# x and a0 written as transposes under the sums, pooled sums on VectorE, Gram-Schmidt's addition on GpSimd, and other orders

### What is the reference?

```python
def L0(x, condition):        # one of three MLPs per sample, or none
    out = where(c == 0, mlp_nr(x), where(c == 1, mlp_tsr(x), where(c == 2, mlp_sr(x), 0)))
    return layernorm(x + out)

def L1(x, domain_id):        # adapter 128 -> 32 -> expert 32x32 of the sample -> 128
    hidden = gelu(x @ down_W.T + down_b)
    hidden = expert(hidden, domain_id) + domain_emb[idx]
    return layernorm(hidden @ up_W.T + up_b + x)

def L2(x, gate_score):       # causal attention (16 heads of 8), then a feed-forward of 512
    h = layernorm(x)
    x1 = x + attention(h) @ Wo + bo
    x2 = x1 + gelu(layernorm(x1) @ W1 + b1) @ W2 + b2
    return x + gate_score * (x2 - x)

def L3(x, safety_score):
    U_o, V_o = gram_schmidt(U), gram_schmidt(V)      # 32 columns, one after the other
    basis = U_o @ V_o.T
    h1 = relu(x.mean(axis=1) @ gate_w1.T + gate_b1)  # pooled over the 32 tokens
    strength = sigmoid(h1 @ gate_w2.T + gate_b2) * sigmoid(safety_score)
    return x + strength * ((x @ basis) @ basis.T[:, :32] @ resp_w.T + resp_b + safety_bias)
```

### Which lines change?

TensorE: where x enters the bank of layer 0 and a0 that of layer 1, the product with the identity becomes a transpose (`is_transpose=True`) that starts the bank, and the biases are added after it instead of before. The pooled sums of the first half are no longer four matmuls and a copy but one VectorE reduction over the transposed output `oF`; those of the second half stay. GpSimd adds Gram-Schmidt's eps to the root that it has just taken, which VectorE did. The orders of calls of all four engines change; four filler matmuls more are among them. The tanh of the safety scores and small set-up operations (`modulation`, `first_gelu`, `zero_vbd`, `value_ones`) keep their work and move.

```diff
@@ L0_skip
                 for c in range(Q):
+                    mm(B1[:, c * P:(c + 1) * P], xF[:, (t * Q + c) * P:(t * Q + c + 1) * P],
+                       ident[:], start=(c == 0), stop=False, is_transpose=True,
+                       skip_group_check=True)
+                for c in range(Q):
                     mm(B1[:, c * P:(c + 1) * P], chosen[:, (t * Q + c) * P:(t * Q + c + 1) * P],
-                       bias_r[0:9, :], start=(c == 0), stop=False, skip_group_check=True)
-                for c in range(Q):
-                    mm(B1[:, c * P:(c + 1) * P], xF[:, (t * Q + c) * P:(t * Q + c + 1) * P],
-                       ident[:], start=False, stop=False, skip_group_check=True)
+                       bias_r[0:9, :], start=False, stop=False, skip_group_check=True)
@@ L1_skip
-                bias(G, UP_B)
+                pe.wait_ge(ld["ident"], 16)
                 pe.wait_ge(s["aF_ready"], t + 1)
                 for c in range(Q):
                     mm(G[:, c * P:(c + 1) * P], aF[t][:, c * P:(c + 1) * P], ident[:],
-                       start=False, stop=False, skip_group_check=True)
+                       start=(c == 0), stop=False, is_transpose=True, skip_group_check=True)
+                bias(G, UP_B, 0, Q, False)
@@ pool_sum, gate_hidden
-                pe.wait_ge(s["o_ready"], Q if t == 0 else Q + c + 1)
+                pe.wait_ge(s["o_ready"], Q + c + 1)
...
                 pe.wait_ge(s["pooled"], t + 1)
+                pe.wait_ge(s["o_ready"], Q)
@@ GpSimd, gs_root
                     .then_inc(s["gs_root"], 1)
+                pool.wait_ge(s["gs_root"], i + 1)
+                nc.gpsimd.tensor_tensor(gsu[:, i:i + 1], gss[:, i:i + 1], gs_eps[:, i:i + 1], ALU.add)\
+                    .then_inc(s["gs_den"], 1)
@@ VectorE
-            def gs_den(i):
-
-                one = slice(i, i + 1)
-                dve.wait_ge(s["gs_root"], i + 1)
-                v.tensor_tensor(gsu[:, one], gss[:, one], gs_eps[:, one], ALU.add)\
-                    .then_inc(s["gs_den"], 1)
...
             def evac_pool(t):
-                dve.wait_ge(s["pool_pre"], t + 1)
-                v.tensor_copy(pool_s[t][:], G[:, 0:HB]).then_inc(s["pooled"], 1)
+                if t == 0:
+                    dve.wait_ge(s["oF_ready"], 1)
+                    v.tensor_reduce(pool_s[t][:], view(oF[t], 0, [(S, HB), (1, S)]), AX.X, ALU.add)\
+                        .then_inc(s["pooled"], 1)
+                else:
+                    dve.wait_ge(s["pool_pre"], 1)
+                    v.tensor_copy(pool_s[t][:], G[:, 0:HB]).then_inc(s["pooled"], 1)
@@ order of GpSimd, start
             gs_root(0)
+            gs_root(1)
+            gs_root(2)
             zero_vbd(0, 0)
             zero_vbd(0, 1)
             zero_vbd(0, 2)
             zero_vbd(0, 3)
-            value_ones(0)
-            gs_root(1)
-            gs_root(2)
             gs_root(3)
@@ order of ScalarE, attention
             exps(0, 2)
+            exps(0, 3)
             evac_q(1)
             split_q(1, 2)
             split_q(1, 3)
-            exps(0, 3)
+            modulation()
             evac_v(1)
@@ order of TensorE, attention
             queries(0, ("z_ready", 2))
+            values(0, ("a1_tmp", 8))
+            fill(S_[2])
+            causal(0, 3, ("h_ready", 8))
             keys(0)
-            values(0, ("a1_tmp", 8))
+            fill(S_[2])
+            fill(S_[2])
+            causal(0, 0, ("hid_ready", 2))
             causal(0, 1, ("hid2_ready", 2))
-            causal(0, 0, ("hid_ready", 2))
-            causal(0, 3, ("h_ready", 8))
...
             subtract(1, 0)
             subtract(1, 1)
+            ff_bias(0, 0)
+            to_F("f", 0, 0, ("cF_ready", 1))
             subtract(1, 2)
+            to_F("f", 0, 1)
             keep_warm(S_[0], 1, ("ex_ready", 5))
             keep_warm(S_[0], 1, ("ex_ready", 5))
             subtract(1, 3)
             context(1, 0, ("ctx_ready", 4))
             context(1, 1)
-            to_F("f", 0, 0, ("cF_ready", 1))
-            to_F("f", 0, 1)
@@ order of TensorE, end
             ff_out(1, 0, 0)
             ff_out(1, 1, 0)
-            pool_sum(0, 0)
-            pool_sum(0, 1)
-            pool_sum(0, 2)
-            pool_sum(0, 3)
-            ff_out(1, 0, 1)
+            ff_out(1, 2, 0)
+            ff_out(1, 3, 0)
+            gate_hidden(0)
             ff_out(1, 1, 1)
+            gs_basis()
             ff_out(1, 2, 1)
-            gate_hidden(0)
-            ff_out(1, 2, 0)
...
```

More of the change, by code:

```diff
@@ L611, in _ @@
             keep_warm(S_[0], 4)
+            keep_warm(S_[0], 1)
             gs_gram()
             keep_warm(S_[0], 1)
-            keep_warm(S_[0], 1)
             L0_first(0, 0)
+            turn_biases()
             L0_first(0, 1)
             L0_first(0, 2)
-            turn_biases()
             L0_first(0, 3)
@@ L621, in _ @@
             L0_skip(0)
+            pick_experts()
             L0_third(0, 0, 2)
-            pick_experts()
             L0_third(0, 2, 4)
@@ L633, in _ @@
             L0_skip(1)
-            L1_down(0, ("h_ready", 5))
             L0_third(1, 0, 2)
             L0_third(1, 2, 4)
+            L1_down(0, ("h_ready", 5))
             L0_third_sr(1)
+            L1_skip(0, ("gs_w", 2))
             L1_expert(0, ("h_ready", 6))
-            L1_skip(0, ("gs_w", 2))
+            fill(G)
             L1_up(0)
-            causal(0, 2, ("h_ready", 7))
-            fill(S_[2])
-            fill(S_[2])
             to_F("a", 1, 0, ("aF_ready", 1))
             to_F("a", 1, 1)
-            fill(S_[2])
-            fill(S_[2])
+            causal(0, 2, ("h_ready", 7))
             fill(S_[2])
@@ L668, in _ @@
             to_F("h", 1, 0, ("hF_ready", 1))
+            to_F("h", 1, 1)
             subtract(0, 0)
-            to_F("h", 1, 1)
             subtract(0, 1)
+            keys(1, ("k_ready", 1))
             subtract(0, 2)
+            subtract(0, 3)
+            values(1, ("v_ready", 1))
             queries(1, ("q_ready", 1))
-            values(1, ("v_ready", 1))
-            keys(1, ("k_ready", 1))
             causal(1, 2, ("ex_ready", 3))
-            subtract(0, 3)
-            causal(1, 0, ("ex_ready", 1))
+            fill(S_[2])
+            fill(S_[2])
             fill(S_[2])
@@ L683, in _ @@
             context(0, 3)
+            causal(1, 1, ("ex_ready", 2))
             causal(1, 3, ("ex_ready", 4))
-            causal(1, 1, ("ex_ready", 2))
+            causal(1, 0, ("ex_ready", 1))
             scores(1, 0)
@@ L710, in _ @@
             ff_in(0, 1, ("ex_ready", 6))
-            ff_bias(0, 0)
-            x1_skip(1, 1, ("ex_ready", 8))
             to_F("c", 1, 0, ("fF_ready", 1))
             to_F("c", 1, 1)
+            x1_skip(1, 0, ("ctx_ready", 8))
+            ff_in(0, 2, ("ex_ready", 7))
+            wo(1, 0)
             ff_out(0, 0, 0)
             ff_bias(0, 1)
-            x1_skip(1, 0, ("ctx_ready", 8))
-            wo(1, 0)
+            x1_skip(1, 1, ("ex_ready", 8))
             wo(1, 1)
-            ff_in(0, 2, ("ex_ready", 7))
+            ff_out(0, 0, 1)
             ff_in(0, 3, ("g_ready", 1))
-            ff_out(0, 0, 1)
             ff_out(0, 1, 0)
@@ L725, in _ @@
             ff_out(0, 2, 0)
-            ff_out(0, 2, 1)
             to_F("f", 1, 0, ("cF_ready", 2))
             to_F("f", 1, 1)
+            ff_out(0, 2, 1)
             ff_out(0, 3, 0)
             ff_out(0, 3, 1)
+            ff_in(1, 0, ("g_ready", 2))
             ff_bias(1, 0)
             ff_bias(1, 1)
-            ff_in(1, 0, ("g_ready", 2))
             ff_in(1, 1, ("g_ready", 3))
@@ L736, in _ @@
             ff_in(1, 3, ("g_ready", 5))
+            ff_out(1, 0, 1)
+            to_F("o", 0, 0, ("fF_ready", 2))
+            to_F("o", 0, 1)
             ff_out(1, 0, 0)
             ff_out(1, 1, 0)
-            pool_sum(0, 0)
-            pool_sum(0, 1)
-            pool_sum(0, 2)
-            pool_sum(0, 3)
-            ff_out(1, 0, 1)
+            ff_out(1, 2, 0)
+            ff_out(1, 3, 0)
+            gate_hidden(0)
             ff_out(1, 1, 1)
+            gs_basis()
             ff_out(1, 2, 1)
-            gate_hidden(0)
-            ff_out(1, 2, 0)
-            response_bias(1, 0, ("g_ready", 6))
-            gs_basis()
-            to_F("o", 0, 0, ("fF_ready", 2))
             gate_out(0)
-            to_F("o", 0, 1)
             gs_matrix(0)
             gs_matrix(1)
-            ff_out(1, 3, 0)
+            pool_sum(1, 0, ("gate_act", 1))
             ff_out(1, 3, 1)
+            to_F("o", 1, 0, ("oF_ready", 1))
             gs_matrix(2)
-            pool_sum(1, 0, ("gate_act", 1))
             pool_sum(1, 1)
@@ L762, in _ @@
             gs_matrix(3)
-            to_F("o", 1, 0, ("oF_ready", 1))
+            to_F("o", 1, 1, ("g_ready", 7))
             gate_hidden(1)
-            response_bias(1, 1, ("g_ready", 8))
+            response_bias(1, 0, ("g_ready", 6))
             response_bias(0, 0, ("gs_mc", 4))
@@ L769, in _ @@
```

(147 more changed lines are left out.)

### What does the profiler show before the change?

How to read it: one execution, slowest core, us unless ns; L and a number is a source line. 1 busy time by engine, 2 the same in 40 slices (tenths; PEclk the granted TensorE clock), 3 DMA queues, 4 the chain that set the end, 5 groups by cost and what they waited for, 6 DMA issues and landing times.

```text
span 108.7 us, 3301 instructions
## 1 busy us (share of the span) xinstructions
PE 98.8 (91%) x1211; PEld 63.3 (58%) x1211; DVE 81.1 (75%) x419; ACT 54.3 (50%) x114; POOL 39.9 (37%) x96
## 2 busy tenths in 40 slices
PE   5998999999999894799898999979999999999980
PEld 1332599435894471349634387935747784877870
DVE  4497655686589998869899996979886848635562
ACT  0056405998505527478669672058576665503110
POOL 0681124283338977504711103450113741110000
PEclk9999999999999999679958999965599999999999
DMA  3692850000000000000000000000000000000005
GB/s 71 199 272 51 277 186 0 9 0 0 0 0 0 3 0 6 6 0 6 0 0 6 6 6 0 9 0 0 6 0 6 0 0 0 0 3 0 0 6 193
DMA packets 2503, 3.61 MB, mean 33 GB/s; under 512 B 322, under 2 KB 1559, under 8 KB 2487
## 3 DMA queue, kind: packets, MB, share of 16 engines
q1 hardware_dynamic: 2144, 3.20, 9.5%
q10 hardware_dynamic: 343, 0.20, 0.6%
HBM read 2.87 MB, written 0.52 MB: 31 GB/s over the span
## 4 chain that ended last, share of the span: by engine, by line
PE 74%; DVE 12%; issue 4%; DMA 3%; POOL 2%; ACT 2%; ACTq 1%; DVEq 0%; POOLq 0%
PE S L508 7%; PE S L561 7%; PE S L351 4%; PE B L420 4%; PE B L469 4%; PE B L371 4%; PE B L529 4%; PE S L516 4%; PE G L567 3%; DMA id_pack<-in_ids 3%; PE G L486 2%; DVE ids L1296 2%; PE B L477 2%; PE B L395 2%; PE B L386 2%
## 5 line engine op out<-in xcount | busy, mean ns | idle before, releaser
L1007 POOL TENSOR_TENSOR gss<-gsw,half_pos 64x1 f32<-64x1 f32 x31 | 16.9, 544 | 43.6 <-DVE gsw L1176 43.4
L1022 POOL TENSOR_TENSOR rstd<-ve,half_neg 128x2 f32<-128x2 f32 x16 | 11.3, 707 | 3.4 <-DVE ve L1264 1.0
L1183 DVE TENSOR_TENSOR gsu<-gss,col 64x1 f32<-64x1 f32 x31 | 4.6, 148 | 9.7 <-POOL gss L1007 9.3
L1195 DVE TENSOR_SCALAR gsc<-gsw,gsr 64x2 f32<-64x2 f32 x31 | 8.6, 279 | 0.9
L351 PE MATMUL S<-xF,w 128*128 128x512 f32 x16 | 8.8, 680 | 0.2 <-DMA xF<-in_xFa 0.2
L508 PE MATMUL S<-htsr,qb 32*128 32x32 f32 x256 | 7.7, 271 | 0.0
L508 PEld LDWEIGHTS S<-htsr,qb 32*128 32x128 f32 x256 | 7.5, 187 | 0.3
L561 PE MATMUL S<-hF,w 128*128 128x512 f32 x16 | 7.6, 605 | 0.0
L907 ACT ACTIVATE ex<-S,col 128x512 f32<-128x512 f32 x8 | 5.5, 687 | 3.7 <-PE S L561 3.6
L1207 DVE SCALAR_TENSOR_TENSOR gsw<-gsw,gsc 64x1 f32<-64x1 f32 (+30 forms) x31 | 7.1, 228 | 0.0
L1214 DVE SCALAR_TENSOR_TENSOR gsw<-gsw,gse 64x31 f32<-64x31 f32 (+30 forms) x31 | 6.8, 220 | 0.0
(11 more groups left out here) (189 smaller groups left out, 230.2 us busy)
## 6 DMA issues: line engine op xcount, KB each, us to landing
w<-in_w SPq DMA_DIRECT2D x1, 512.0 KB, 5.0
w<-in_w0b SPq DMA_DIRECT2D x1, 320.0 KB, 3.0
w<-in_w SPq DMA_DIRECT2D x1, 288.0 KB, 2.8
xF<-in_xFa SPq DMA_DIRECT2D x1, 256.0 KB, 3.3
xF<-in_xFb SPq DMA_DIRECT2D x1, 256.0 KB, 4.4
w<-in_w SPq DMA_DIRECT2D x1, 256.0 KB, 4.7
out_dram<-res SPq DMA_DIRECT2D x1, 256.0 KB, 2.1
out_dram<-res SPq DMA_DIRECT2D x2, 128.0 KB, 1.7
```

What stands on the lines that cost most here:

```text
L1007: nc.gpsimd.tensor_tensor(gss[:, i:i + 1], gsb[i % 2][:, 0:1], half_pos[:], ALU.pow)\
L1022: nc.gpsimd.tensor_tensor(rstd[:, two], ve[:, two], half_neg[:, 0:2], ALU.pow)\
L1195: v.tensor_scalar(view(gsc, i, [(R, 2)], rows=2 * R), view(gsw, i, [(2 * R + (i % 2) * (R + 1) - i, 2)], rows=2 * R), gsr[:, one], gsr[:, ...
```

### How long did it take before?

| | us |
|---|---|
| time, median of 2 runs (110.61 to 111.32) | 110.96 |
| time of the profiled execution | 110.47 |
| its span in the trace | 108.7 |
| TensorE matmuls busy | 98.8 |
| VectorE busy | 81.1 |
| ScalarE busy | 54.3 |
| GpSimd busy | 39.9 |

### Faster or slower?

The edit cost 2.6% of the run time.

The changed kernel takes 113.67 us in the median of 11 executions, the kernel before 110.7 us beside it. The ratio is 1.0255 with a 95% interval of 1.0196 to 1.0314: the change made the kernel slower by about 2.5%. One of the 11 took 471.13 us; the others took 112.28 to 116.62 us. The granted clock falls at other places from one execution to the next, so a ratio takes in only the executions within 1.5% of a kernel's fastest, while medians and ranges are of all.

The account below looks back on a forecast made before the run. TensorE, busy 98.8 of 108.7 us, was taken to bound the kernel. Savings of 1.3, 0.2, 0.8, 0.3 and 0.3 us less 0.5 us lost gave about 2.4 us off 110.96: 108.5 us, range 105.8 to 111.3.

Parts of the forecast that it names:

- each transposed group of x: Where x enters the bank, two groups: four transposes at 0.44 us replace eight matmuls at 1.09 us, saving 1.3 us on the chain.
- moving the early memsets: At the clamp of the ids, 2.65 us beside GpSimd's memsets: placing these after two more roots saves 0.3 us of TensorE waiting.
- the eps on GpSimd: In Gram-Schmidt: about 0.1 us lost in each of the last five steps, 0.5 us; VectorE's shorter queue returns perhaps 0.3 us.
- the pooled sums on VectorE: First half's pooled sums, 0.79 us on the chain, go to VectorE and run beside ff_out, saving 0.8 us.
- the order and the clock: In two attention stretches at granted clock 0.70 and 0.62, order changes most and four filler matmuls are added; counted as nothing.
- The sum: All savings and losses over the whole kernel together: about 2.4 us off 110.96 us.
- The way to the other side: Longer TensorE waits in the attention, low clock a few us longer, extra ScalarE table loads: near 113 us; slower had chance 0.13.
- The extra table loads for the moved tanh: On ScalarE, the tanh moved between the exponentials costs extra table loads; part of the case ending near 113 us, no own size.

### Why was the prediction wrong?

The prediction was 108.5 us, faster; the kernel takes 113.67 us and is slower by 2.5%.

The main cause that the runs show is that work taken off TensorE came back as waiting, of two kinds.

The first is the supply of instructions. They reach TensorE in transfers of 16 KB (ten in the kernel before), and breaks that no engine released come 255 or 256 records apart and end 1.2 to 1.6 us after such a transfer has landed. In the second half's values and in the first context TensorE runs 256 instructions in 1.3 to 1.6 us, and where the next block is late inside them it stands idle. The transposes shorten its program by 30 instructions ahead of the attention, which moves these places. The kernel before lost 0.43 and 0.26 us there; with the transposes alone it lost 2.11 us in one break and took 112.05 to 115.12 us, against 109.88 to 112.33. With the same transposes and 16 tiny matmuls, which restore the length, its trace has no such break and it took 108.75 to 111.39 us, ratio 0.9856 (0.9770 to 0.9942). For the transposes alone this is shown. For the whole change it is shown in part: with 32 such matmuls in the changed kernel the ratio was 1.0104 (1.0035 to 1.0173) instead of 1.0255 (1.0196 to 1.0314), 1.5 of the 2.5 points, while by the medians of all executions it was 0.8 point.

The second kind is waits for other engines, and the changed kernel's one trace, 111.83 us, consists of it. It shows no break of the first kind. Half clock lay over the second half's values (0.53 from 54 to 61 us), where the burst took 1.65 us, and the transfers had landed 1.7 and 1.3 us before the two places were reached, just in time:

```profile
59.63 1.65 PE L488 MATMUL G<-w,hF 128*32 128x32 f32 x128
...
63.33 1.57 PE L531 MATMUL B<-vbd,exT 128*32 128x36 f32 x128
```

Even so its span is 1.3 us longer than before: TensorE is busy 0.8 us less and idle 2.1 us more. Its waits for normalised halves, values and queries grew by 2.9 us, and others shrank. Which edit makes these waits, no run told apart. That breaks come on top in the other executions is inferred: the kernel with the same TensorE program and the eps back on VectorE showed 1.64 us of them. But that execution took 110.39 us, no more than the kernel before, while its other three took 115.1 to 115.2 us.

Step by step:

- The prediction gave each transposed group of x 0.65 us, 1.3 us on the chain. The saving of TensorE time was right, 0.45 us against 1.09. As time of the kernel it is not shown: with the program's length restored the transposes gave 1.4%, but two of those four executions had a clock of 0.984, and at 0.937 it took 110.11 us, where the kernel before took 110.20. In the changed kernel the step failed: of the two groups one is left on the chain, and TensorE waited 3.3 us for ScalarE at the transposes of the normalised halves instead of 1.6.
- It gave 0.3 us to moving the early memsets, beside which the ids took 2.65 us. The ids now take 0.16 us and the second product starts 0.72 us earlier. But the memsets then stretched a Gram-Schmidt operation from 0.28 to 1.86 us, the clock was at 0.57 from 16 to 20 us, where it had been 1.00, and the first half's a0 came 0.59 us later than before.
- It took 0.5 us for the eps on GpSimd, 0.1 us in each of the last five steps of Gram-Schmidt, and said that VectorE takes over there. A step grew from 2.01 to 2.08 us. But in the kernel before the chain stays on TensorE from 72 to 104 us, over those steps. Moved alone, the addition cost nothing that shows: ratio 0.9887 (0.9751 to 1.0023), although VectorE's wait for GpSimd grew from 9.3 to 14.3 us. Under the new orders it was not settled.
- It gave 0.8 us to the pooled sums on VectorE. This was not run by itself. The last response ends 1.35 us late, less than the 1.85 us by which the second context ends late, so something behind it gained 0.5 us; the pooled sums may be part of that.
- It counted nothing for the order and the clock. This is the main step that failed. The sum took durations off TensorE's chain as if all else stayed in place. It gave no term to new waits for the other engines, which came to 2.9 us in the changed kernel's trace. Nor did it give one to the time in which TensorE has no instruction, 2.11 us in one break with the transposes alone, though the trace of the kernel before showed two such waits in the attention.
- The way to the other side that was named, to near 113 us, had three parts. TensorE does wait longer in the attention, 0.6 us each for queries and values. The extra table loads for the moved tanh did not happen: ScalarE loads three tables before and after. The mean clock did not fall by much in the profiled execution, 0.937 to 0.930. So of the three parts the trace shows the first alone, and the breaks were not named.

Still open is the rest, 1% by the ratio and nearly 2% by the medians. The traces offer two places in the attention, not told apart by a run: the new order makes the second half's queries the last of its three products, so that the evacuation of its values ends at 66.75 instead of 64.5 us, and a half clock from 67 to 71 us (0.57, where the kernel before had 1.00) falls on work for which the chain lies on TensorE. Putting TensorE's old order back there made the kernel slower (ratio 1.0444), but with breaks of 2.3 us and a mean clock of 0.875, so it does not acquit the order.

### What carries over to other kernels?

Look in the trace for idle time of TensorE that nothing released ("issue") inside bursts of tiny matmuls. Where it is there, an edit far ahead that only removes instructions can cost more than it saves, as 30 fewer instructions did here, and each comparison of two orders may also compare two positions of the program: restore its length with a few tiny matmuls in a wait before judging the edit, and compare executions at the same granted clock. A shorter engine is worth only what its next wait leaves, so read who ends that wait before adding up savings.

### What did the runs show of the hardware?

- TensorE can run out of instructions: 2.11 us after 107 of 128 small matmuls, at a place in the burst that moved with the count of instructions ahead of it (after 92 with 30 instructions more). Such breaks came 255 or 256 records apart and ended 1.2 to 1.6 us after a 16 KB transfer of instructions had landed.
- A small VectorE operation beside GpSimd's memsets took 2.64 us instead of 0.16 us, and another 1.86 instead of 0.28 us when the memsets moved next to it. The Trainium skill, page "SBUF — State Buffer", section "SBUF: two separate sides", says that the port pair which VectorE and GpSimd share is an exclusive lock, held for a whole instruction by whichever starts first. The trace agrees in part: both operations ended within 0.04 us of the last memset, but they stood over a row of four memsets, not over one instruction, and the record of the first begins 0.48 us before the first memset.
- A stretch of low clock near 16 to 20 us comes and goes without a change of TensorE's program: it was 0.60 with the eps alone moved and 1.00 in the kernel before, with the same program. It was 0.57 in the changed kernel and 1.00 there with the padding. What goes before it was not found. It stayed with the run of light expert matmuls parted from the transposes (0.77 from 10 to 20 us) and with products in place of the transposes (0.84).
